# A transformer layer on eight cores: the high parts of one stack are written and read ahead of the low parts

**Profiler page.** The page is one execution under the profiler, slowest core; times in us unless marked ns, Lnnn a source line. Parts: engine busy times, 40 slices in busy tenths (PEclk is TensorE's granted clock), DMA queues, the critical chain, the costliest instruction groups (busy, mean ns, idle before and its releaser), DMA issues.

```text
span 217.9 us, 7951 instructions; the slowest of 8 cores (209.7 to 217.9 us)
## 1 busy us (share of the span) xinstructions
PE 184.6 (85%) x3379; PEld 128.8 (59%) x3379; DVE 146.3 (67%) x386; ACT 149.5 (69%) x254; POOL 106.4 (49%) x118
## 2 busy tenths in 40 slices
PE   0078689869989869999897996999989899999995
PEld 0045432333436547677674675757656589999994
DVE  0594558998789937989787595942414186777663
ACT  2054799998997938967666565678878865555561
POOL 8930046688999914999996888600000004400000
PEclk9999999999999958999999699999999999999999
DMA  5800373804714488464766588253433000000000
GB/s 125 252 0 2 70 86 71 87 0 106 195 41 99 131 179 236 132 152 102 193 162 204 174 186 250 57 131 97 121 100 98 3 5 0 5 3 12 5 0 12
DMA packets 15363, 21.15 MB, mean 97 GB/s; under 512 B 3296, under 2 KB 9696, under 8 KB 14816
## 3 DMA queue, kind: packets, MB, share of 16 engines
q1 hardware_dynamic: 14032, 15.99, 31.1%
q0 software_dynamic: 1152, 4.19, 7.0%
q10 hardware_dynamic: 144, 0.47, 1.1%
HBM read 14.69 MB, written 4.39 MB: 88 GB/s over the span
## 4 chain that ended last, share of the span: by engine, by line
PE 53%; ACT 15%; DVE 10%; issue 9%; DMA 4%; POOL 2%; ACTq 0%; DVEq 0%; SPq 0%
PE psO L1443 11%; PE psS L1357 7%; PE psM L1526 7%; DVE mx L959 5%; PE psS L1512 5%; PE psS L1397 5%; PE psS L1293 3%; ACT xn L770 3%; DMA pst<-p_parts 3%; PE psM L1309 2%; ACT ex L675 2%; POOL pp L529 2%; ACT prob L675 2%; PE psM L1262 2%; DMA p_parts<-pp 2%
## 5 line engine op out<-in xcount | busy, mean ns | idle before, releaser
L770 ACT ACTIVATE xn<-psS 128x1024 f32<-128x1024 f32 x64 | 65.2, 1023 | 28.0 <-PE psS L1357 27.5
L959 DVE TENSOR_REDUCE mx<-psM 128x1 f32<-128x512 f32 x90 | 57.6, 684 | 14.0 <-PE psM L1309 13.3
L1309 PE MATMUL psM<-kst,qb 64*128 64x512 f16 x112 | 42.3, 396 | 3.6 <-DVE mx L946 1.7
L1443 PE MATMUL psO<-xn,V 128*17 128x128 f32 x1024 | 41.9, 283 | 0.1
L1397 PE MATMUL psS<-qb,kst 64*128 64x128 f16 x512 | 37.2, 221 | 0.8 <-issue 0.8
L1357 PE MATMUL psS<-acur,pst 48*128 48x64 f16 x768 | 31.4, 193 | 5.3 <-issue 3.9
L1357 PEld LDWEIGHTS psS<-acur,pst 48*128 48x128 f16 x768 | 21.4, 96 | 16.0 <-issue 13.3
L1443 PEld LDWEIGHTS psO<-xn,V 128*17 128x17 f32 x1024 | 22.9, 98 | 8.4 <-issue 2.2
L1397 PEld LDWEIGHTS psS<-qb,kst 64*128 64x128 f16 x512 | 24.9, 97 | 1.1 <-issue 1.1
L185 POOL TENSOR_TENSOR newton<-rstd 128x1 f32<-128x1 f32 x6 | 1.2, 194 | 44.3 <-DVE rstd L166 44.0
L823 ACT ACTIVATE G<-psS,b1s 128x128 f32<-128x128 f32 x43 | 15.4, 367 | 10.0 <-PE psS L1512 5.3
(11 more groups left out here) (210 smaller groups left out, 319.6 us busy)
## 6 DMA issues: line engine op xcount, KB each, us to landing
p_parts<-pp SPq DMA_DIRECT2D x8, 512.0 KB, 4.4
pst<-p_parts SPq DMA_DIRECT2D x12, 256.0 KB, 4.3
xs<-w POOLq DMA_DIRECT2D x4, 512.0 KB, 7.0
xT<-w POOLq DMA_DIRECT2D x4, 512.0 KB, 5.8
pst<-w SPq DMA_DIRECT2D x4, 512.0 KB, 4.2
kst<-pst SPq DMA_DIRECT2D x12, 128.0 KB, 4.5
pst<-p_parts SPq DMA_DIRECT2D x12, 128.0 KB, 3.0
xs<-x SPq DMA_DIRECT2D x4, 256.0 KB, 7.3
```

Of the source, the lines that this page charges most:

```text
L770: nc.scalar.activation(ET[:, k % 2, :], psS[:, k % 2, :], ACT.Exp).then_inc(s["exps"], 1)
L959: nc.vector.reduce_max(mx[:, job.m:job.m + 1], max_banks[job.bank], AX_X).then_inc(s["mxused"], 1)
L1309: nc.tensor.matmul(out, qb[side, n, gr].rearrange("p z i -> p (z i)"), kst[side, gr, cols(c)], start=True, stop=True).then_inc(s["mxs"], 1)
L1443: ins = nc.tensor.matmul(psO[32 * r:32 * r + VW, a * P:(a + 1) * P], V[:, j, at, :], ET[:, k % 2, at * P:(at + 1) * P], start=j == 0 and a ...
```

**Old kernel.**

- median time: 219.37 us (219.34 to 219.4)
- the profiled execution's own time: 219.7 us
- its span, slowest core (core 4): 217.9 us; the other cores 209.7 to 215.9 us
- TensorE matmul busy: 184.6 us (85%)
- VectorE / ScalarE / GpSimd busy: 146.3 / 149.5 / 106.4 us
- chain that ended last: PE 53%, ACT 15%, DVE 10%, issue 9%, DMA 4%, POOL 2%
- `p_parts<-pp`, 8 issues of 512 KB: 4.4 us to landing
- `pst<-p_parts`, 12 of 256 KB and 12 of 128 KB: 4.3 and 3.0 us to landing

**Reference program.**

```python
attn_scores = jnp.einsum('bihd,bjhd->bhij', q, k) / scale
li = x @ rel_W[:, :d].T
lj = x @ rel_W[:, d:].T
logits = li[:, :, None, :] + lj[:, None, :, :] + rel_b
relation_probs = jax.nn.softmax(logits, axis=-1)
bias = jnp.einsum('bijk,hk->bhij', relation_probs, logical_bias)
gate = jnp.transpose(jax.nn.sigmoid(x @ gate_W.T + gate_b), (0, 2, 1))[..., None]
attn_scores = attn_scores + gate * bias
attn_weights = jax.nn.softmax(attn_scores, axis=-1)
out = jnp.einsum('bhij,bjhd->bihd', attn_weights, v).reshape(b, s, d)
```

**Modification.** For the stack (0, 1, 0) SyncE no longer waits for high and low parts together. It waits for the high parts, writes them alone (256 KB), waits for that write, and reads the rows that hold only high parts; then it waits for the low parts, writes them (256 KB), waits, and reads the 32 whole rows of each side. The reads of the high rows no longer wait for the reads of the whole rows. The other stacks are as before.

```diff
+                def first_highs(t, c, w):
+
+                    k, mine = half_of(t, c), slice(w * UQ, (w + 1) * UQ)
+                    high = p_dram[k, mine, 0:4:2].rearrange("(b v i) r n -> v (i r) b n", v=SIDES, i=IB)
+                    blocks = slice(w * UB, (w + 1) * UB)
+                    sp.wait_ge(s["hi"], place(t, c) + 2)
+                    sp.dma_start(p_dram[k, mine, 0:4:2], pp[mine, k % 2, 0:4:2]).then_inc(s["p_high"], 16)
+                    sp.wait_ge(s["p_high"], 16)
+                    for v in range(SIDES):
+                        sp.dma_start(stacks[t, c][v * SIDE + WHOLE_ROWS:v * SIDE + ROWS, blocks],
+                                     high[v]).then_inc(s[f"st_in{c}{w}{v}"], 16)
+
+                def lows_behind(t, c, w):
+
+                    k, mine = half_of(t, c), slice(w * UQ, (w + 1) * UQ)
+                    whole = p_dram[k, mine].rearrange("(b v i) a n -> v (i a) b n", v=SIDES, i=IB)
+                    blocks = slice(w * UB, (w + 1) * UB)
+                    sp.wait_ge(s["lo"], place(t, c) + 2)
+                    sp.dma_start(p_dram[k, mine, 1:4:2], pp[mine, k % 2, 1:4:2]).then_inc(s[f"p_out{w}"], 16)
+                    sp.wait_ge(s[f"p_out{w}"], 16 * (k + 1))
+                    for v in range(SIDES):
+                        sp.dma_start(stacks[t, c][v * SIDE:v * SIDE + WHOLE_ROWS, blocks],
+                                     whole[v]).then_inc(s[f"st_in{c}{w}{v}"], 16)
+
...
                 stack_landed(0, 0, 0)
-                parts_made(0, 1)
-                write_parts(0, 1, 0)
-                read_stack(0, 1, 0)
+                first_highs(0, 1, 0)
+                lows_behind(0, 1, 0)
                 sp.wait_ge(s["p_out1"], 16)
                 write_parts(0, 1, 1)
                 stack_landed(0, 1, 0)
```

More of the change, by code:

```diff
@@ L278, in layer @@
                  "acur", "mxs", "mxused", "zero_sh", "sh", "sh_top", "sh_ps", "shrow", "zero_o", "own", "scores",
-                 "exps", "av", "osb", "o_ps", "den", "att", "aT_ps", "aT", "y_ps", "bo", "y", "st",
+                 "exps", "av", "osb", "o_ps", "p_high", "den", "att", "aT_ps", "aT", "y_ps", "bo", "y", "st",
                  "w1_in0", "w1_in1", "w2_in", "w_sc", "w_hi", "w_lo", "b1_sc", "xn2", "xt2_ps", "xt2", "x_hi", "x_lo", "h_ps",
```

**Predicted.** TensorE's stall at step 8 was taken as the limit: 1.6 to 2.3 us from the stall plus 1 to 2 from the clock, 3 to 4 in all, part lost at step 40, 2.4 kept: 217.0 us, between 213.8 and 219.8.

**Effect.** Faster: a run takes 1.9% less time than it did.

The changed kernel took 216.75 us in the median against 219.43 us for the kernel before, measured together. The ratio is 0.9813, 95% interval 0.9743 to 0.9883, that is 4.1 us less, with 2.6 to 5.6 us possible. The ratio compares only each kernel's fast executions, those within 1.5% of its fastest and with no die held back at a lower clock, so it gives more than the 2.7 us between the medians, which are over all executions. The spans of the cores say the same in another way: averaged over the eight cores and all executions on record, 214.2 us before (25 executions, run beside the experiments) and 211.0 us after (12). The gain is clear of the noise; whether it is over 2% is not. The forecast was 217.0 us, a ratio of 0.989: the time fell inside its range, and the gain by the ratio was larger than its 2.4 us.

The account below looks back on a forecast made before the run.

Parts of the forecast that it names:

- When the stack lands: Stack (0, 1, 0), before step 8: low write lands at 71 to 72 us, whole rows at 75.5 to 76.4.
- The wait at step 8: TensorE's stall before step 8 falls from 2.3 us to between 0 and 0.7, saving 1.6 to 2.3 us.
- The slow clock (1.2 GHz) behind it: Behind the stall, between 80 and 84 us, the granted clock of 0.53 should recover, worth 1 to 2 us more.
- What is lost again later: At step 40 TensorE waits 1.87 us for stack (1, 1, 0); part of 3 to 4 us is lost, 2.4 kept.
- SyncE's sequence: SyncE's own transfers come about 2 us earlier, which helps the stack (1, 1, 0) that step 40 needs.

**Why the forecast had the right direction and too small a gain.**

The main cause: before the change TensorE stood idle in front of step 8 for 2.0 to 3.5 us on every core, waiting for the stack (0, 1, 0), the block of split relation probabilities that steps 8 to 15 read, and then ran at half clock for 3.4 or 6.8 us (the slow clock, below). After it, TensorE did not wait there on any core and no slow clock followed. Steps 7 to 16 (called the stage here, and counted between the starts of their exponentials) took 15.4 us instead of 19.3, and the kernel took 0.9813 of its time (0.9743 to 0.9883), 4.1 us less. Two changed kernels whose stack landed early, but with TensorE held up in front of step 8, lost the gain: with 2.7 us of extra matmuls the ratio to the kernel before was 0.9984 (0.9952 to 1.0015), and with an idle wait of 3.9 to 8.6 us it was 1.0264. So the gain lies in that wait.

The direction and the mechanism were right. That the median of 216.75 us lies 0.25 us from the forecast is luck: the sum took off a loss at step 40 that does not exist, and by the ratio its gain was 1.7 us short.

Point by point:

- When the stack lands. Counted from the low parts being ready on core 4, it took 11.7 us before; the forecast had 9.2 to 10.1 us, made of 1.1 to 1.9 us until SyncE reached the low write, 3.5 to 4 us for that write and about 4.5 us for the whole reads. Measured: 1.0, 3.2 and 4.3 us, together 8.5 us. On this core each term was a little too large, the write of half the bytes most; over eight cores the whole took 12.0 us before and 8.7 after in the mean.
- The wait at step 8. Forecast 0 to 0.7 us; measured none on eight cores, with 0.7 us to spare on core 4 (the stack landed at 73.92, step 8 began at 74.61) and 0.4 to 1.3 us on the eight.
- The slow clock (1.2 GHz) behind it. Forecast 1 to 2 us. It held: with matmuls filling the wait of the old kernel, the stack as late as ever, core 4 kept a granted clock of 2.4 GHz and took 17.3 us instead of 19.2 for steps 7 to 16; with 2.7 us of extra matmuls in front of step 8 of the changed kernel the eight cores took 17.4 us in the mean, against 19.3 with the idle wait of the kernel before. Per matmul, core 4 ran 77 of them in 4.00 busy us at a granted clock of 0.53 and 110 at 1.00. The Trainium skill ("TensorE: Matmul & The Clock Gate", "What's actually happening") names 1.2 and 2.4 GHz as the two states, with the lower one after idleness. The traces agree: the low stretches came behind the wait on 8 of 8 cores before (mean wait 2.6 us), on 7 of 8 with a mean wait of 2.2 us, on 2 of 8 with a mean wait of 1.0 us, and on none without one.
- What is lost again later. This is the step that failed. The forecast took 3 to 4 us gross and kept only 2.4, because it read a pause of 1.87 us on core 4 of the old kernel as a wait at step 40 for the stack (1, 1, 0), which an earlier TensorE would have to wait for all the longer. From step 16 to step 63 the cores took 72.4 us before and 72.8 after: 0.4 us given back, where the forecast took off about 1 to 1.5. And the pause was no wait for a stack. The row of TensorE's timeline ahead of the pause, and the true start of step 40, in the kernel before:

```profile
130.39 0.26 PE L1357 MATMUL psS<-acur,ex 48*128 48x64 f16 x6
...
135.67 0.29 PE L1357 MATMUL psS<-acur,pst 48*128 48x64 f16 x6
```

  TensorE stopped after six of eight matmuls that stand behind one wait and ran the other two at 132.52; all eight read `ex`, the stack of steps 32 to 39. The stack of step 40 lies in `pst`; its first matmuls begin at 135.67 with no idle time in front, 3.3 us after it had landed (132.34). That it landed near the end of the pause was a coincidence. On no core was TensorE idle in front of the first matmul of step 40, before the change or after it. Core 6 of the old kernel had a pause of 1.81 us at about that step, but behind its first matmuls, which had run at 129.55:

```profile
129.55 0.29 PE L1357 MATMUL psS<-acur,pst 48*128 48x64 f16 x6
...
133.30 0.26 PE L1357 MATMUL psS<-acur,pst 48*128 48x64 f16 x6 [1.81 <-issue]
```

  A wait for this stack does exist in other runs, on single cores: 1.29 us with only the reads unchained, 1.53 us with only the write moved ahead, 0.57 us with SyncE held back.
- SyncE's sequence. The forecast said that its running 2 us earlier would help the later stacks. On core 4 it ran 4.0 us earlier (73.97 against 78.01 for the next stack's reads). The gain did not need it: with SyncE held so that the next stack's reads on core 4 went out at 77.66 instead of 73.97 us, the ratio was 0.9811 (0.9731 to 0.9891).

Which part of the edit does it? The whole gain needs two parts together. With only the wait between whole and high reads removed, four reads shared the transfer engines and took 6.5 us on core 4, TensorE still waited 0.5 to 1.7 us, and steps 7 to 16 took 17.4 us, half of the gain of the stage; ratio 0.9954 (0.9902 to 1.0007). With only the high write moved ahead and the reads chained as before, the wait was 2.2 us in the mean and the stage took 19.2 us; ratio 0.9993 (0.9944 to 1.0042). In the change the high reads are in flight while the low parts are being written, and then only the 4.3 us of the whole reads stand behind the low write. The Trainium skill ("DMA: Bandwidth & Descriptors", "Anatomy of one DMA — SWDGE (gpsimd) path") describes a transfer's cost as a fixed part of about 2 us plus bytes over bandwidth, for the GpSimd path. Here, on SyncE's path, core 4 shows the same shape: 256 KB written in 3.2 us and 512 KB in 4.1, so halving the bytes saved 0.9 us; what paid was to take a whole transfer out of the chain.

How much of the 4.1 us at the end is the wait and how much the clock is open. In the stage the wait was 2.6 us and the slow clock 1.3 to 1.9: 1.3 is what is left of 19.3 us less 15.4 less 2.6, and it is too small, as the changed kernel's stage holds 1.0 us of stops inside groups of matmuls that the kernel before has not; 1.9 is 19.3 less the 17.4 us with extra matmuls in place of the wait, and neither of those stages has such stops. But the changed kernel with 2.7 us of busy matmuls put in front of step 8, and no slow clock, took 0.9984 (0.9952 to 1.0015), less of a gain over the kernel before than the 1.9 us that its stage showed (17.4 against 19.3 us). Its later steps, 16 to 63, took 73.9 us, 1.5 more than before. Added instructions may have caused that themselves, as the last section argues; it was not tested.

**What to carry to other kernels.**

When a stage waits for a chain of dependent transfers, ask which pieces of the data exist earlier than the rest, and send those through the whole chain, write and read, while the rest is still being made; writing them early alone gave a ratio of 0.9993 here, and issuing all reads together 0.9954, against 0.9813 for both. Value a wait on TensorE by more than its length: here 2.6 us of idle time had 1.3 to 1.9 us of slow clock behind it. And before a later pause is charged against a gain, look at which buffer the matmul behind it reads, and whether it stands in front of a group or in the middle of one.

**What the runs showed of the hardware that was not expected.**

TensorE stops in the middle of matmuls that have no semaphore to wait for. On core 6 of the changed kernel with twelve extra matmuls in front of step 8, the 16 products with V of one step sit behind a single wait, ahead of the first; these are two pieces of such a group:

```profile
105.44 0.61 PE L1469 MATMUL psO<-xn,V 128*17 128x128 f32 x11
...
109.07 0.40 PE L1469 MATMUL psO<-xn,V 128*17 128x128 f32 x5 [3.02 <-issue]
```

Eleven ran, then TensorE was idle for 3.02 us, then five. The pause of 1.87 us that the forecast took for a wait is another. The changed kernel's core 4 stood idle for 1.95 us before 86.25, at a step that needs no new stack, which is the gap in its 84 to 88 us stretch; a stretch at 1.2 GHz began 0.6 us behind it, and its steps 7 to 16 are the longest (17.3 us). It too falls inside a group of eight:

```profile
84.07 0.23 PE L1380 MATMUL psS<-acur,pst 48*128 48x64 f16 x4
86.25 0.23 PE L1380 MATMUL psS<-acur,pst 48*128 48x64 f16 x4 [1.95 <-issue]
```

The profile page of the changed kernel counts transfers of instructions (packets, MB, share of 16 engines):

```profile
q8 instruction: 26, 0.43, 1.0%
```

The 26 packets of 16 KB go out through the whole run beside the data, and the stops follow them. The eight profiled executions have 177 stops over 0.3 us inside a group of matmuls of one line and one buffer, between 68 and 160 us, on all cores together. Every one of them ended 1.0 to 1.9 us (median 1.5) after a 16 KB instruction packet had finished, whereas a moment taken at random from that window lies so in 18% of cases. So these stops are waits for instructions. That the packets come late because data transfers load the same engines is only argued. It would also explain why the two kernels with 10 and 12 more matmuls had longer steps 24 to 31 (12.7 and 13.2 us in the mean, against 11.6 before and 11.7 after; the other kernels had 11.5 to 12.2). These stops differ from core to core: steps 16 to 63 took 69.5 to 76.3 us on the cores of one execution before the change. That spread is why a cause worth 1 us could not be resolved at the end of the kernel and had to be read from the stage.
